# A two-layer residual block on 1,024 tokens: the weight matrices multiplied with each other first, then one wide and one narrow layer on x

**Profile.** How to read it: one execution, slowest core, us unless ns; L and a number is a source line. 1 busy time by engine, 2 the same in 40 slices (tenths; PEclk the granted TensorE clock), 3 DMA queues, 4 the chain that set the end, 5 groups by cost and what they waited for, 6 DMA issues and landing times.

```text
span 78.5 us, 1042 instructions
## 1 busy us (share of the span) xinstructions
PE 74.3 (95%) x390; PEld 61.5 (78%) x390; DVE 49.4 (63%) x124; ACT 22.4 (29%) x46; POOL 0.8 (1%) x8
## 2 busy tenths in 40 slices
PE   4999999999899999999999999999999999999950
PEld 2349988877589988888888998888889988788940
DVE  0076629989949979910799999903636992032920
ACT  6377365195018426000927400011000000030000
POOL 4000000000000000000000000000000000000000
PEclk9999999999999999999999999999999999999999
DMA  0988899991000000000000000000076400000394
GB/s 9 296 291 272 312 334 391 391 343 50 0 8 0 0 0 0 0 0 0 0 8 0 0 0 0 0 0 0 0 216 190 129 8 0 0 0 0 104 288 143
DMA packets 7268, 7.42 MB, mean 95 GB/s; under 512 B 640, under 2 KB 4736, under 8 KB 7264
## 3 DMA queue, kind: packets, MB, share of 16 engines
q1 hardware_dynamic: 7264, 7.37, 29.0%
HBM read 5.27 MB, written 2.10 MB: 94 GB/s over the span
## 4 chain that ended last, share of the span: by engine, by line
PE 69%; DVE 13%; DMA 8%; SPq 4%; issue 1%; ACT 1%
PE ps_wide L487 14%; PE ps_wide L489 13%; PE ps_wide L488 13%; PE ps_narrow L448 9%; DMA w_raw<-in_w 8%; PE ps_narrow L453 6%; DVE x_lo L284 3%; PE ps_wide L504 3%; PE ps_wide L506 2%; PE ps_wide L505 2%; PE ps_wide L520 2%; SPq L175 2%; DVE w_lo L284 2%; PE ps_narrow L511 1%; DVE h_sum L297 1%
## 5 line engine op out<-in xcount | busy, mean ns | idle before, releaser
L487 PE MATMUL ps_wide<-x_hi,w_hi 128*128 128x512 f32 (+1 forms) x64 | 25.1, 393 | 0.0
L489 PE MATMUL ps_wide<-x_hi,w_lo 128*128 128x512 f32 (+1 forms) x64 | 24.6, 384 | 0.0
L488 PE MATMUL ps_wide<-x_lo,w_hi 128*128 128x512 f32 (+1 forms) x64 | 24.5, 383 | 0.0
L489 PEld LDWEIGHTS ps_wide<-x_hi,w_lo 128*128 128x128 f32 x64 | 12.0, 188 | 2.5
L488 PEld LDWEIGHTS ps_wide<-x_lo,w_hi 128*128 128x128 f32 x64 | 12.1, 189 | 2.1
L487 PEld LDWEIGHTS ps_wide<-x_hi,w_hi 128*128 128x128 f32 x64 | 12.0, 188 | 2.2
L211 ACT ACTIVATE x_hi<-resid 128x512 fp32r<-128x512 f32 (+1 forms) x17 | 9.7, 602 | 7.3 <-DVE resid L344 6.0
L284 DVE TENSOR_TENSOR x_lo<-resid,x_hi 128x512 fp32r<-128x512 f32 (+1 forms) x17 | 10.3, 654 | 1.1 <-ACT x_hi L211 1.0
L211 ACT ACTIVATE lowT<-ps_narrow 96x512 fp32r<-96x512 f32 x2 | 1.2, 595 | 24.5 <-PE ps_narrow L511 24.5
L377 DVE TENSOR_TENSOR resid<-ps_wide,resid 128x512 f32<-128x512 f32 (+1 forms) x8 | 4.9, 652 | 5.1 <-PE ps_wide L520 4.9
L284 DVE TENSOR_TENSOR w_lo<-w_raw,w_hi 128x512 fp32r<-128x512 f32 x8 | 5.2, 686 | 1.9 <-ACT w_hi L211 1.9
(11 more groups left out here) (66 smaller groups left out, 66.2 us busy)
## 6 DMA issues: line engine op xcount, KB each, us to landing
resid<-in_x SPq DMA_DIRECT2D x8, 256.0 KB, 5.5
w_raw<-in_w SPq DMA_DIRECT2D x8, 256.0 KB, 6.7
out<-resid SPq DMA_DIRECT2D x7, 256.0 KB, 2.7
a_raw<-in_a SPq DMA_DIRECT2D x1, 320.0 KB, 6.4
aw_raw<-in_aw SPq DMA_DIRECT2D x1, 272.0 KB, 2.8
b_raw<-in_b SPq DMA_DIRECT2D x1, 256.0 KB, 6.7
out<-resid SPq DMA_DIRECT2D x2, 128.0 KB, 2.4
b_raw<-in_b SPq DMA_DIRECT2D x3, 64.0 KB, 6.0
```

The lines of the kernel that those rows point to most:

```text
L487: nc.tensor.matmul(acc, w_hi[n][:, o, k, :], t_hi[:, js, k, :], start=(k == 0), stop=False)
L488: nc.tensor.matmul(acc, w_hi[n][:, o, k, :], t_lo[:, js, k, :], start=False, stop=False)
L489: nc.tensor.matmul(acc, w_lo[n][:, o, k, :], t_hi[:, js, k, :], start=False, stop=False)
```

**Timings so far.**

| what | us |
|---|---|
| median of 3 executions (80.08 to 80.63) | 80.25 |
| the profiled execution, first to last instruction (its span) | 78.5 |
| TensorE matmul busy / weight load busy | 74.3 / 61.5 |
| VectorE busy / ScalarE busy | 49.4 / 22.4 |
| TensorE first real matmul (after nine matmuls on zeros) | 5.13 |
| TensorE last matmul ends (75.42 + 0.28) | 75.70 |
| granted TensorE clock, mean | 1.000 |

**Task.**

```python
# x: 32 x 32 x 512 float32 = 1024 tokens of 512 features
logits = x @ Wr.T + 5 * one_hot(language)           # Wr 8 x 512
gates  = softmax over the two largest logits, 0 elsewhere
h      = einsum('td,erd->ter', x, A)                # 8 experts, rank 16: 128 columns
x1     = x + x @ W0.T + 2 * einsum('ter,te,eor->to', h, gates, B)   # W0 512 x 512
low    = x1 @ A1[labeler]                           # 5 labelers, rank 32: 160 columns
out    = x1 + x1 @ W1.T + 0.5 * low @ B1.T          # W1 512 x 512
```

**Patch.** No x1 is formed. With R the columns W1 + I and A1 (512 + 160 = 672), the kernel multiplies W0 + I by R, and B0 by R, on the chip. The first product M has 512 x 672, the second (named `cd`) 128 x 672. A row of 672 columns fills parts of two PSUM banks (384 and 288 columns). On x there is then one narrow product of 296 columns (160 of M, 128 expert, 8 router) for each of eight tiles, and one wide product with M's 512 columns. The gated experts go through `cd` into the wide banks, and through `cd`'s 160 columns (`low_gates`) into the labeler sums. The identity is added to the raw weights by VectorE (`add_eye`), so the residual is in M and the results are only copied out of PSUM, by ScalarE and VectorE in turn. The weights are loaded first, x after them; x's tokens lie innermost. The matmuls on zeros are seven and one short one. Removed lines are those of the functions above and mostly left out here.

```diff
-    WARMUPS = 9
...
+    WARMUPS, SHORT_WARMUPS = 7, 1
...
+        def a_bank(j):
+            return bank[j % K][:, part_a]
+        def b_bank(j):
+            return bank[4 + j % K][:, 0:RW - CUT]
+        def h_bank(t):
+            return bank[(7, 5, 6)[t % 3]]
...
+        BLOCKS = [(c, o, toks(c), bank[o]) for c in range(CH) for o in range(K)]
+        c, o, s, b = BLOCKS.pop()
+        BLOCKS += [(c, o, slice(s.start, s.start + HALF), b), (c, o, slice(s.start + HALF, s.stop), bank[5])]
+        def acc(n):
+            c, o, s, b = BLOCKS[n]
+            return b[:, s.start - c * N:s.stop - c * N]
...
+            sp.dma_start(lr_raw[:, 0, NEAR + CUT:], lr[:, 0, NEAR + CUT:]).then_inc(first_in, 16)
+            sp.dma_start(lr_raw[:, 0, 0:NEAR + CUT], lr[:, 0, 0:NEAR + CUT]).then_inc(rest_in, 16)
+            sp.dma_start(lr_raw[:, 1, :], lr[:, 1, :]).then_inc(lr_in[1], 16)
+            sp.wait_ge(rest_in, 16)
+            sp.dma_start(lr_raw[:, 2, :], lr[:, 2, :]).then_inc(lr_in[2], 16)
+            sp.wait_ge(lr_in[1], 16)
+            sp.dma_start(lr_raw[:, 3, :], lr[:, 3, :]).then_inc(lr_in[3], 16)
+            sp.dma_start(b0_raw[:, :, :], b0).then_inc(b0_in, 16)
+            sp.wait_ge(lr_in[2], 16)
+            for c in range(CH):
+                for k in range(K):
+                    sp.dma_start(xy[:, k, toks(c)], x[:, k, toks(c)]).then_inc(x_in[c][k], 16)
+                if c == 0:
...
+            for i, j in enumerate(far(0)):
+                hi(l_hi[:, 0, blk(j)], l0_far[:, blk(i)], l0_far_hi_ok)
+            act.wait_ge(rest_in, 16)
+            hi(l_hi[:, 0, blk(1)], l0_near[:, blk(1)], l0_near_hi_ok)
+            act.wait_ge(eye_ok, 1)
+            hi(l_hi[:, 0, blk(0)], l0_near[:, blk(0)], l0_near_hi_ok)
+            hi(r_hi[:, 0, part_a], r_raw(0, part_a), r0_a_hi_ok)
+            for k in range(1, K):
+                act.wait_ge(lr_in[k], 16)
+                hi(l_hi[:, k, pair(far(k))], l_raw(k, pair(far(k))), l_far_hi_ok)
+                act.wait_ge(eye_ok, k + 1)
+                hi(r_hi[:, k, 0:RW], r_raw(k), r_hi_ok)
+                hi(l_hi[:, k, pair(near(k))], l_raw(k, pair(near(k))), l_near_hi_ok)
+            act.wait_ge(b0_in, 16)
+            hi(b0_hi[:, :, :], b0_raw[:, :, :], b0_hi_ok)
...
+            def mn_half(j):
+                act.wait_ge(a_done, j + 1)
+                hi(mn_hi[:, j, part_a], a_bank(j), mn_hi_ok)
+                act.wait_ge(b_done, j + 1)
+                hi(mn_hi[:, j, part_b], b_bank(j), mn_hi_ok)
...
+            def out_copy(n):
+                c, o, s, b = BLOCKS[n]
+                act.wait_ge(wide_done, n + 1)
+                act.activation(xy[:, o, s], acc(n), ACT.Copy).then_inc(out_ok[n], 1)
...
+            def add_eye(k):
+                dve.wait_ge(lr_in[k] if k > 0 else rest_in, 16)
+                blocks = lr_raw[:, k, 0:(D + RW) // P * P].rearrange("p (b c) -> p b c", c=P)
+                both = blocks[:, 0:3:2, :] if k == 0 else blocks[:, k:k + K + 1:K, :]
+                dve.tensor_tensor(both, both, ident[:, :].unsqueeze(1).to_broadcast([P, 2, P]), ALU.add).then_inc(eye_ok, 1)
+            dve.memset(zeros[:, :], 0.0).then_inc(zeros_set, 1)
+            dve.wait_ge(first_in, 16)
+            dve.tensor_copy(r_hi[:, 0, part_b], r_raw(0, part_b)).then_inc(r0_b_hi_ok, 1)
+            dve.wait_ge(r0_b_hi_ok, 1)
+            lo(r_lo[:, 0, part_b], r_raw(0, part_b), r_hi[:, 0, part_b], r0_b_lo_ok)
+            dve.wait_ge(ident_set, 2)
+            add_eye(0)
+            dve.wait_ge(l0_far_hi_ok, 2)
+            lo(l_lo[:, 0, pair(far(0))], l0_far, l_hi[:, 0, pair(far(0))], l0_lo_ok)
+            dve.wait_ge(l0_near_hi_ok, 2)
+            lo(l_lo[:, 0, pair(near(0))], l0_near, l_hi[:, 0, pair(near(0))], l0_lo_ok)
+            dve.wait_ge(r0_a_hi_ok, 1)
+            lo(r_lo[:, 0, part_a], r_raw(0, part_a), r_hi[:, 0, part_a], r0_a_lo_ok)
+            add_eye(1)
+            for k in range(1, K):
+                dve.wait_ge(r_hi_ok, k)
+                lo(r_lo[:, k, 0:RW], r_raw(k), r_hi[:, k, 0:RW], r_lo_ok)
+                if k < K - 1:
+                    add_eye(k + 1)
...
+            def mn_half(j):
+                dve.wait_ge(mn_hi_ok, 2 * j + 1)
+                lo(mn_lo[:, j, part_a], a_bank(j), mn_hi[:, j, part_a], mn_lo_ok)
+                dve.wait_ge(mn_hi_ok, 2 * j + 2)
+                lo(mn_lo[:, j, part_b], b_bank(j), mn_hi[:, j, part_b], mn_lo_ok)
...
+            def pick_x(c):
+                s = slice(c * TPC, (c + 1) * TPC)
+                dve.tensor_tensor(low_masked[:, s, 2, :].rearrange("p j (r l) -> p j r l", l=L),
+                                  hb[:, s, low_x_cols].rearrange("p j (r l) -> p j r l", l=L),
+                                  lab_mask[:, s, :].unsqueeze(2).to_broadcast([P, TPC, R1, L]), ALU.mult).then_inc(low_x_ok, 1)
...
+            def out_copy(n):
+                c, o, s, b = BLOCKS[n]
+                dve.wait_ge(wide_done, n + 1)
+                dve.tensor_copy(xy[:, o, s], acc(n)).then_inc(out_ok[n], 1)
...
             top_two(0)
             gate(0)
...
             hgT_half(0)
...
...
             pick_labeler(0)
             lowT_half(0)
+            hgT_half(1)
+            for n in range(1, K, 2):
+                out_copy(n)
             pick_labeler(1)
             lowT_half(1)
+            for n in range(K + 1, len(BLOCKS), 2):
+                out_copy(n)
...
+            def mm(to, stationary, moving, start=False, stop=False):
+                return nc.tensor.matmul(to, stationary, moving, start=start, stop=stop)
+            def high_high(part, to, j, k, start=False):
+                mm(to, l_hi[:, k, blk(j)], r_hi[:, k, part], start=start)
+            def high_low(part, to, j, k):
+                mm(to, l_hi[:, k, blk(j)], r_lo[:, k, part])
+            def low_high(part, to, j, k, stop=False):
+                return mm(to, l_lo[:, k, blk(j)], r_hi[:, k, part], stop=stop)
...
+            def narrow(t):
...
                 for k in range(K):
+                    mm(h_bank(t)[:, 0:NW], x_hi[:, k, s], mn_hi[:, k, narrow_cols], start=(k == 0))
+                    mm(h_bank(t)[:, 0:NW], x_hi[:, k, s], mn_lo[:, k, narrow_cols])
+                    last = mm(h_bank(t)[:, 0:NW], x_lo[:, k, s], mn_hi[:, k, narrow_cols], stop=(k == K - 1))
+                last.then_inc(h_done, 1)
...
+            def low_gates(c):
                 pe.wait_ge(hgT_hi_ok, c + 1)
                 pe.wait_ge(hgT_lo_ok, c + 1)
+                for i in range(TPC):
+                    mm(bank[4 + i][:, 0:2 * LR].rearrange("p (h n) -> p h n", h=2), hgT_hi[:, c, blk(i)], cd[:, :, D:RW], start=True)
+                    mm(bank[4 + i][:, 0:LR], hgT_lo[:, c, blk(i)], cd[:, 0, D:RW], stop=True).then_inc(low_done, 1)
...
+            def wide(n):
+                c, o, s, b = BLOCKS[n]
+                for k in range(K):
+                    mm(acc(n), mn_hi[:, k, blk(o)], x_hi[:, k, s], start=(k == 0))
+                    mm(acc(n), mn_hi[:, k, blk(o)], x_lo[:, k, s])
+                    mm(acc(n), mn_lo[:, k, blk(o)], x_hi[:, k, s])
+            def experts_out(n):
+                c, o, s, b = BLOCKS[n]
+                cols = slice(s.start - c * N, s.stop - c * N)
+                mm(acc(n), cd[:, 0, blk(o)], hgT_hi[:, c, cols])
+                mm(acc(n), cd[:, 0, blk(o)], hgT_lo[:, c, cols])
+                mm(acc(n), cd[:, 1, blk(o)], hgT_hi[:, c, cols])
...
             def labelers_out(n):
...
+            pe.wait_ge(r0_b_hi_ok, 1)
+            for n, j in enumerate(far(0)):
+                pe.wait_ge(l0_far_hi_ok, n + 1)
+                high_high(part_b, b_bank(j), j, 0, start=True)
+            pe.wait_ge(r0_b_lo_ok, 1)
+            for j in far(0):
+                high_low(part_b, b_bank(j), j, 0)
+            for n, j in enumerate((1, 0)):
+                pe.wait_ge(l0_near_hi_ok, n + 1)
+                high_high(part_b, b_bank(j), j, 0, start=True)
+                high_low(part_b, b_bank(j), j, 0)
...
+            for k in range(1, K - 1):
+                pe.wait_ge(r_hi_ok, k)
+                pe.wait_ge(l_far_hi_ok, k)
+                for j in far(k):
+                    high_high(part_a, a_bank(j), j, k)
+                    high_high(part_b, b_bank(j), j, k)
+                pe.wait_ge(l_near_hi_ok, k)
+                for j in near(k):
+                    high_high(part_a, a_bank(j), j, k)
+                    high_high(part_b, b_bank(j), j, k)
+                pe.wait_ge(r_lo_ok, k)
+                for j in range(K):
+                    high_low(part_a, a_bank(j), j, k)
+                    high_low(part_b, b_bank(j), j, k)
+                pe.wait_ge(l_lo_ok, k)
+                for j in range(K):
+                    low_high(part_a, a_bank(j), j, k)
+                    low_high(part_b, b_bank(j), j, k)
+            pe.wait_ge(r_hi_ok, K - 1)
+            pe.wait_ge(l_far_hi_ok, K - 1)
+            pe.wait_ge(l_near_hi_ok, K - 1)
```

(291 more changed lines are left out.)

276 lines of the change are left out of this document (115 added, 161 removed).

**After the run.** The edit saved 7.6% of the run time.

The kernel takes 74.24 us (median of 7, 74.11 to 74.63) against 80.18 us before (median of 7): a ratio of 0.9243, interval 0.9212 to 0.9274. It is 5.94 us faster, twice what was forecast. The profiled execution's span fell from 78.5 to 72.6 us.

What follows compares the result with a forecast made beforehand. TensorE was taken to bound the kernel, busy 74.3 of 78.5 us. From 80.25 us, less 2.1 (TensorE work) and 1.0 (earlier start), plus 0.2 (waiting), came 77.3 us, with 75.9 to 79.3 in eight cases of ten.

Steps and rivals of the forecast that it cites:

- TensorE bounds the kernel, sum its spacings: Whole kernel: TensorE, busy 74.3 of 78.5 us, sets the time, so matmul spacings are summed; net gain there 2.1 us.
- The price of a middle-sized matmul: Matmuls between 272 and 512 columns: costs interpolated as 0.144 us for 288, 0.147 for 296, 0.156 for 320, 0.181 for 384.
- the added work: M and B0's product 19.5 us, narrow tiles 14.1, gates' labeler part 2.1: together 35.7 us, against 37.8 removed.
- A short matmul is hardly cheaper than a longer one: Old expert tiles: a 136-column matmul costs 0.10 us, hardly less than 0.137 for one of twice the width.
- The start 1.0 us earlier: Kernel start: a high-part copy of 128 columns is enough, so TensorE begins near 4.1 us, not 5.13; 1.0 us gained.
- the gaps of the first block of M: First contraction block, while weights land and the identity is added: gaps about as large as the narrow tiles' before.
- The forecast's route to a slower kernel: Starved start keeps the whole first contraction block at 1.2 GHz: its 3.9 us double, about 81.2 us; slower given 0.05.
- Waits for VectorE in the middle: Second chunk's gates and first chunk's labeler sums share VectorE's queue, just in time for the transposes; 0.2 us of waiting allowed.
- The tail stays: End of the kernel: the copy and last store were to take as long as before, no change.

**Why the prediction had the right sign and half the size.**

The forecast was 77.3 us, 2.95 us below the kernel before; measured are 74.24. The main cause of the measured 5.94 us: TensorE's stream sets the end of both kernels, and the changed kernel needs less of it, by fewer columns and, more than that, because no narrow product on x runs on the weight-load floor any more. On x the kernel before moved 28,416 narrow columns in matmuls of 272, 320, 136 and 160 columns, in 15.7 us where nothing disturbed it (two expert stages of 3.75 and two labeler stages of 4.1, rows below); the changed kernel moves the same number in matmuls of 296, in 13.06 us. Cutting a third of those matmuls into 160 and 136 columns again, with nothing else changed, cost 2.63 us (74.24 to 76.87). That is the largest single part. The others: columns elsewhere, 1.7 us (a wide layer of 22.1 us out; M and B0's product, five stages of some 3.68, 18.4 us, and the gates' labeler part, 2.0 us, in); an earlier start, 1.0 us, less some 0.5 us of slow first matmuls; waits of the first layer that are gone, some 0.6 us; a tail shorter by 0.3 us. That is 5.7 us; 0.2 are not placed.

Busy time by stretch in the kernel before (stretch, length, PE busy and count, granted clock, DMA share, GB/s), the second chunk's expert stage and the first chunk's labeler stage:

```profile
24.47:28.22 3.75, 3.75 (x33) 1.00 0.00 0
42.45:46.54 4.09, 4.09 (x34) 1.00 0.00 0
```

- **TensorE bounds the kernel, sum its spacings.** Right. The changed kernel's chain that ended last lies to 95% on TensorE, and with B0's product computed twice, whose stage is 3.67 us, the time rose by 3.73 us.
- **The price of a middle-sized matmul.** This is the step that failed, a term of the sum that was mis-sized. The prediction split the old tile of four 272-column and four 136-column matmuls at the start of the second four (0.55 and 0.39 us), took 0.137 us for 272 columns, and interpolated from there to 0.23 us at 512: 0.144 for 288, 0.147 for 296, 0.181 for 384. Measured are 0.132, 0.136 and 0.174. The tile's total was right (3.75 / 4 = 0.94 us), its split was not: when a third of the changed kernel's 296-column matmuls were cut in two, a short matmul came to 0.11 us, which leaves (0.94 - 0.44) / 4 = 0.125 us for 272 columns, on the measured line of the others. Through 60 pairs and 96 narrow matmuls the added work was put at 35.7 us and is 33.5 at its undisturbed rate: 2.2 of the 3.0 us that were not forecast.
- **A short matmul is hardly cheaper than a longer one.** Read rightly, but not followed to its cause. With half the columns in the kernel before's short matmuls the time stayed (ratio 0.9991); with half the weights too, a row of four, of which three were halved, took 0.29 us in place of 0.39. The floor goes with the weights loaded, though not in proportion. The Trainium skill ("TensorE: Matmul & The Clock Gate", section "LDWEIGHTS (loading the stationary operand)") has a load last its columns divided by 1.2, in ns: as an estimate 107 ns for 128, with which the measured 0.11 us agrees, and 53 for 64, where some 75 were measured. Read as a floor, the short matmul's price would have told that half the matmuls of an old tile stand on it and none of a new one.
- **The start 1.0 us earlier.** Right for the first matmul (4.11 us, forecast 4.1), though what that one waited for last was VectorE's copy of 288 columns and not the 128-column copy of the forecast. Wrong for what followed: the gaps of the first block of M were to be as large as those of the old first expert stage. That stage lost 4.37 - 3.75 = 0.62 us, the block 4.82 - 3.68 = 1.14. The profile names no wait of TensorE in that time; its 288-column matmuls were spaced 0.24 us, the 1.2 GHz level, until between 6.16 and 6.55 us. The forecast's route to a slower kernel had a start at that level, but through the whole block; it lasted some 2 us. With two full matmuls on zeros in place of the short one ahead of it the level rose at about the same point, and the second block began only 0.25 us later.
- **Waits for VectorE in the middle.** 0.2 us were allowed and the profile shows none: the transposes of the first labeler sums start at 48.44 us, 0.23 us after the matmul ahead of them. The removed layer's own waits were not counted. In the kernel before (timeline of TensorE) the transposes and the experts' output came late:

```profile
17.56 0.39 PE L489 MATMUL ps_wide<-x_hi,w_lo 128*128 128x512 f32 x1
17.99 0.63 PE L495 MATMUL ps_narrow<-ident,hg 128*128 128x128 f32 x4
...
20.99 0.39 PE L489 MATMUL ps_wide<-x_hi,w_lo 128*128 128x512 f32 x1
21.60 0.47 PE L504 MATMUL ps_wide<-hgT_hi,b_hi 128*128 128x512 f32 x1 [0.22 <-DVE hgT_lo L284]
```

  Against the usual 0.23 us these two steps took 0.43 and 0.61 us: 0.6 us that the view of waits shows as 0.22 only. VectorE had finished their inputs just before, at 17.84 and 21.45 us.
- **The tail stays.** It fell from 2.8 to 2.5 us; the last copy is ScalarE's and no longer an addition by VectorE. That is not where most of it lies: from the last matmul's end to the issue of the last store it takes 0.50 us before (75.70 to 76.20) and 0.44 after (70.11 to 70.55), and from there to the end 2.3 and 2.05. Why the store ended sooner is not shown.

So the whole difference of 3.0 us between forecast and measured gain adds up as 2.2 (prices of the middle widths) + 0.6 (waits of the old layer) + 0.3 (tail) + 0.2 (waits that did not come) - 0.5 (first block) = 2.8; 0.2 us are not placed.

**What to carry to other kernels.**

Count TensorE's work as columns plus a little, with a floor for each matmul of the time that its weights take to load (here 0.11 us for 128 weight columns in float32r), and look for stages under that floor: merging narrow products until each matmul streams some 300 columns gained more here than the columns saved by the algebra. Price a mixed group by its total and a model with a floor, not by the start of each kind, and check the price at a second width before interpolating. Work brought forward into the time of TensorE's lower clock level gained, in the two executions compared, about half of what it moved.

**What the runs showed of the hardware.**

Three things stand out. Cutting a short matmul's columns in half, from 136 to 68, saved nothing, while cutting its weight columns from 128 to 64 saved about 0.035 us. The granted clock of the profile's page is not the whole record of TensorE's level: it reads 1.00 from the first instruction on while 288 columns take 0.24 us, the 1.2 GHz level. And the level can fall again early in a kernel: in the profiled execution of the kernel before with half the columns and weights in its short matmuls, TensorE waited 0.83 us for a late tile of x, and the granted clock read 1.00 up to 8.0 us, 0.50 from 8.4 to 15.0 and 1.00 from 15.5 on. That the wait brought the fall is not shown; it is one execution. Of that execution, first a row of TensorE's timeline, then rows of busy time by stretch (stretch, length, PE busy and count, granted clock, DMA share, GB/s):

```profile
8.38 1.27 PE L448 MATMUL ps_narrow<-aw_split,x_hi 128*128 128x272 f32 x4 [0.83 <-ACT x_hi L211]
```

Stretches behind it (in the last the clock rose again):

```profile
9.00:10.00 1.00, 1.00 (x8) 0.50 1.04 371
...
12.00:14.00 2.00, 2.00 (x6) 0.50 1.04 390
14.00:16.00 2.00, 2.00 (x7) 0.72 1.03 371
```

Four 272-column matmuls took 1.07 us there (8.38 to 9.45) in place of 0.55.
